# Leaky ReLU of attention scores as one ScalarE activation, with the loops written out

## The edit

The scaled copy on ScalarE becomes one parametric ReLU out of PSUM, and the VectorE maximum between the bank and the copy goes away, with its entries in VectorE's order. The row maximum and the next score matmuls then wait for ScalarE's semaphore. The counts of `top_ready` and `e_joined` change accordingly. All `Fori` loops, of both parts and of the DMA queue, become Python loops, so that their passes are written out as straight code.

```diff
-    (0, "expand", 0), (2, "statistics", 2), (2, "moments", 2), (0, "leaky", 0), (0, "maxima", 0),
-    (3, "inverse", 2), (2, "shift", 2), (3, "divide", 2), (0, "leaky", 1), (0, "maxima", 1),
-    (3, "statistics", 3), (0, "leaky", 2), (3, "moments", 3), (0, "maxima", 2), (0, "leaky", 3),
+    (0, "expand", 0), (2, "statistics", 2), (2, "moments", 2), (0, "maxima", 0),
+    (3, "inverse", 2), (2, "shift", 2), (3, "divide", 2), (0, "maxima", 1),
+    (3, "statistics", 3), (3, "moments", 3), (0, "maxima", 2), 
...
-            with engine.Fori(1, SETS) as it:
+            for it in range(1, SETS):
                 beats(it, NZ, False, False)
...
-            with engine.Fori(1, PAIRS) as it:
+            for it in range(1, PAIRS):
                 turns(it, 2 * L, False, False)
...
-                    nc.scalar.mul(score[:, Z, n % H, :], b0, SLOPE).then_inc(t_ready[Z], 1)
+                    nc.scalar.activation(score[:, Z, n % H, :], b0, ACT.Prelu, alpha=SLOPE).then_inc(t_ready[Z], 1)
...
                 elif name == "leaky":
 
+                    dve.wait_ge(e_joined[Z], at(it, K, K - 1))
+                    joined = score[:, Z, UE % H, :]
+                    V.scalar_tensor_tensor(out=joined, in0=joined, scalar=SLOPE, in1=joined, op0=ALU.mult,
+                                           op1=ALU.max).then_inc(e_joined[Z], 1)
+                elif name == "maxima":
                     if n == UE:
...
+                        dve.wait_ge(e_joined[Z], at(it, K, K))
                     else:
                         dve.wait_ge(t_ready[Z], at(it, U, n + 1))
-                        V.tensor_tensor(score[:, Z, n % H, :], b0, score[:, Z, n % H, :],
-                                        ALU.max).then_inc(top_ready[Z], 1)
-                elif name == "maxima":
-                    dve.wait_ge(top_ready[Z], at(it, 2 * U, 2 * n + 1))
                     V.tensor_reduce(top[:, Z, n, :], g4(score[:, Z, n % H, :]), AX.X, ALU.max).then_inc(top_ready[Z], 1)
...
-                        pe.wait_ge(top_ready[Z], at(it, 2 * U, 2 * n - 1))
+                        pe.wait_ge(t_ready[Z], at(it, U, n))
                     mm(b0, big_ident[:, :], mask[:, Z, m, :], start=True, stop=False)
```

More of the change, by code:

```diff
@@ L86 @@
     (3, "low_rows", 1), (0, "shift", 0), (2, "join", 3), (2, "leaky", 4), (2, "maxima", 4), (3, "expand", 1),
-    (1, "inverse", 0), (1, "divide", 0), (3, "leaky", 5), (3, "maxima", 5), (1, "statistics", 1),
+    (1, "inverse", 0), (1, "divide", 0), (3, "maxima", 5), (1, "statistics", 1),
     (1, "moments", 1), (2, "inverse", 1), (2, "divide", 1), (0, "low_rows", 0), (1, "shift", 1),
-    (0, "expand", 0), (2, "statistics", 2), (2, "moments", 2), (0, "leaky", 0), (0, "maxima", 0),
-    (3, "inverse", 2), (2, "shift", 2), (3, "divide", 2), (0, "leaky", 1), (0, "maxima", 1),
-    (3, "statistics", 3), (0, "leaky", 2), (3, "moments", 3), (0, "maxima", 2), (0, "leaky", 3),
+    (0, "expand", 0), (2, "statistics", 2), (2, "moments", 2), (0, "maxima", 0),
+    (3, "inverse", 2), (2, "shift", 2), (3, "divide", 2), (0, "maxima", 1),
+    (3, "statistics", 3), (3, "moments", 3), (0, "maxima", 2),
     (3, "shift", 3), (0, "maxima", 3),
@@ L403, in _ @@
                 sp.dma_start(edge_a_c[:, k:k + 1], edge_a[k].rearrange("(c o) -> c o", o=1)).then_inc(edge_in, 16)
-            with sp.Fori(1, PAIRS) as it:
+            for it in range(1, PAIRS):
                 for X in XS:
@@ L425, in _ @@
                 load_types(0, Z)
-            with sp.Fori(1, SETS) as it:
+            for it in range(1, SETS):
                 for Z in ZS:
@@ L480, in step @@
                     s = g4(score[:, Z, n % H, :])
-                    pool.wait_ge(top_ready[Z], at(it, 2 * U, 2 * n + 2))
+                    pool.wait_ge(top_ready[Z], at(it, U, n + 1))
                     nc.gpsimd.tensor_tensor(s, s, top[:, Z, n, :].unsqueeze(2).to_broadcast([P, G, P]),
@@ L756, in step @@
                     else:
-                        dve.wait_ge(e_joined[Z], at(it, K - 1, n - 1))
+                        dve.wait_ge(e_joined[Z], at(it, K, n - 1))
                     V.tensor_tensor(score[:, Z, UE % H, :], b1 if n % 2 else b0, score[:, Z, UE % H, :],
@@ L949, in step @@
                     if n == 3:
-                        pe.wait_ge(e_joined[Z], at(it, K - 1, 1))
+                        pe.wait_ge(e_joined[Z], at(it, K, 1))
                     b = b1 if n % 2 else b0
```

## The program it belongs to

```python
x = _layernorm(x + L0(x, adj))      # three steps of a gated graph network
x = _layernorm(x + L1(x, adj))      # graph attention, 4 heads
x = _layernorm(x + L2(x, adj))      # attention by edge type, 4 types
x = _layernorm(x + L3(x, adj))      # graph attention, 1 head
# L1, for each head (L3 is the same with one head and adj > 0):
logits = leaky_relu(s_src[:, :, None] + s_dst[:, None, :], 0.2)
logits = where(adj == 1, logits, -9e15)
out = softmax(logits, axis=2) @ f
# L2: alpha = leaky_relu of one of four scores, chosen by adj; softmax; times hidden
```

## Baseline

| what | before |
|---|---|
| time, median of three runs | 861.47 us |
| profiled execution, its own time | 852.52 us |
| its span | 850.8 us |
| busy: TensorE matmul / VectorE / ScalarE / GpSimd | 737.8 / 615.9 / 548.3 / 338.9 us |
| chain that ended last: PE / DVE / ACT / issue | 67 / 16 / 10 / 5% |
| L593, scaled copy out of PSUM, 80 of them | 592 to 594 ns each |
| L769, maximum with PSUM, 80 of them | 690 to 691 ns each |
| ScalarE table loads | 3 (L500, L533, L596), 1283 ns each |

### Profiler output for the unedited kernel

How to read it: one execution, slowest core, us unless ns; L and a number is a source line. 1 busy time by engine, 2 the same in 40 slices (tenths; PEclk the granted TensorE clock), 3 DMA queues, 4 the chain that set the end, 5 groups by cost and what they waited for, 6 DMA issues and landing times.

```text
span 850.8 us, 12566 instructions
## 1 busy us (share of the span) xinstructions
PE 737.8 (87%) x3937; PEld 577.3 (68%) x3977; DVE 615.9 (72%) x1669; ACT 548.3 (64%) x1115; POOL 338.9 (40%) x360
## 2 busy tenths in 40 slices
PE   5999999999999955798889889888988888898862
PEld 4777777777777733586677667667767766776651
DVE  4797888878888763256788767677876786776652
ACT  3676767767777644346677767676766686676532
POOL 0121212121222222245556646565665566555421
PEclk9999999999999985568799868898876997787765
DMA  4201202022020100000000002000002000000000
GB/s 108 75 26 50 74 0 74 1 73 74 0 74 18 31 13 0 13 13 2 12 13 14 1 13 64 4 10 13 12 0 62 13 12 1 12 13 0 13 13 25
DMA packets 45558, 22.11 MB, mean 26 GB/s; under 512 B 3153, under 2 KB 45521, under 8 KB 45521
## 3 DMA queue, kind: packets, MB, share of 16 engines
q1 hardware_dynamic: 44304, 21.70, 9.3%
q10 hardware_dynamic: 1216, 0.00, 0.1%
HBM read 17.51 MB, written 4.19 MB: 26 GB/s over the span
## 4 chain that ended last, share of the span: by engine, by line
PE 67%; DVE 16%; ACT 10%; issue 5%; POOL 1%; DMA 0%; SPq 0%; DVEq 0%; POOLq 0%; ACTq 0%
PE bank_a L831 5%; PE bank_b L831 5%; PE bank_a L833 4%; PE bank_b L833 4%; PE bank_a L832 4%; PE bank_b L832 4%; PE bank_a L837 4%; ACT x L562 3%; PE bank_b L837 3%; PE bank_b L899 3%; PE bank_a L915 2%; PE bank_b L938 2%; PE bank_b L915 2%; PE bank_a L938 2%; DVE score L769 2%
## 5 line engine op out<-in xcount | busy, mean ns | idle before, releaser
L482 POOL TENSOR_TENSOR score<-score,top 128x512 f32<-128x512 f32 x96 | 105.4, 1097 | 156.0 <-DVE top L773 155.7
L456 POOL TENSOR_TENSOR zh<-z_g,h_t 128x512 f32<-128x512 f32 x32 | 41.2, 1289 | 150.1 <-ACT z_g L539 150.1
L596 ACT ACTIVATE score<-score 128x512 f32<-128x512 f32 x96 | 61.0, 635 | 36.6 <-POOL score L482 36.5
L468 POOL TENSOR_TENSOR rstd<-ve,minus_half 128x4 f32<-128x4 f32 x64 | 68.6, 1072 | 5.0
L773 DVE TENSOR_REDUCE top<-score 128x4 f32<-128x512 f32 x96 | 65.2, 680 | 2.4
L562 ACT ACTIVATE x<-y,nmr,rstd 128x128 f32<-128x128 f32 x128 | 52.6, 483 | 11.3 <-DVE nmr L730 11.3
L456 POOL TENSOR_TENSOR zh<-z_g,x_t 128x512 f32<-128x512 f32 x16 | 20.7, 1293 | 95.8 <-ACT z_g L539 95.8
L769 DVE TENSOR_TENSOR score<-bank_a,score 128x512 f32<-128x512 f32 x40 | 27.6, 690 | 42.5 <-ACT score L593 42.5
L769 DVE TENSOR_TENSOR score<-bank_b,score 128x512 f32<-128x512 f32 x40 | 27.6, 691 | 40.5 <-ACT score L593 40.5
L527 ACT CAST h_hi<-h_t 128x512 fp32r<-128x512 f32 x32 | 19.8, 620 | 49.7 <-DVE h_t L695 49.7
L472 POOL TENSOR_TENSOR prob_t<-x_t,edge_a_c 128x512 f32<-128x512 f32 x48 | 49.2, 1039 | 0.7 <-ACT x_t L567 0.7
(11 more groups left out here) (225 smaller groups left out, 2359.6 us busy)
## 6 DMA issues: line engine op xcount, KB each, us to landing
x_in<-in_x SPq DMA_DIRECT2D x8, 512.0 KB, 3.9
typ_in<-in_adj SPq DMA_DIRECT2D x8, 512.0 KB, 5.2
y_all<-in_x SPq DMA_DIRECT2D x8, 512.0 KB, 6.2
typ_in<-in_adj SPq DMA_DIRECT2D x16, 256.0 KB, 3.4
out_x<-score SPq DMA_DIRECT2D x16, 256.0 KB, 2.3
w_raw<-in_L_gnn_w_ih SPq DMA_DIRECT2D x1, 192.0 KB, 2.9
w_raw<-in_L_gnn_weight SPq DMA_DIRECT2D x1, 192.0 KB, 3.2
w_raw<-in_L_gnn_w_hh SPq DMA_DIRECT2D x1, 192.0 KB, 3.3
```

Source lines behind the costliest of these rows:

```text
L456: nc.gpsimd.tensor_tensor(zh[:, X, :], z_g[:, X, :], old[:, X, :], ALU.mult).then_inc(zh_ready[X], 1)
L468: nc.gpsimd.tensor_tensor(rstd[:, Z, n, :], ve[:, Z, n, :], minus_half[:, :], ALU.pow).then_inc(ln_pool[Z], 1)
L482: nc.gpsimd.tensor_tensor(s, s, top[:, Z, n, :].unsqueeze(2).to_broadcast([P, G, P]), ALU.subtract).then_inc(sub_ready[Z], 1)
L596: nc.scalar.activation(score[:, Z, n % H, :], score[:, Z, n % H, :], ACT.Exp).then_inc(p_ready[Z], 1)
```

## Measured

The kernel now needs 3.7% less time.

The changed kernel took 817.73 us (median of ten runs) beside 851.88 us for the kernel before (ten runs): a ratio of 0.963, 95% interval 0.959 to 0.968, or 34 us less. Ratios leave out runs more than 1.5% above the fastest of the same kernel (the slow state), which the medians count. The profiled execution took 811.74 us, with a span of 810.0 us.

The account below looks back on a forecast made before the run. It looked to TensorE, busy 351 of 400 us in the steady stretch at clock 0.83, and its waits. About 12, 16 and 5 us sum to 33 us; 861 less 33 gives 828 us, range 800 to 850.

Parts of the forecast that it names:

- The time, 828 us in 800 to 850, and faster: Whole kernel: 828 us, range 800 to 850; chances 0.78 faster by over 2%, 0.15 within 2%, 0.07 slower by over 2%.
- forecast saving of 33 us: Second part: about 12 us of waits for the maximum, 16 us for expanded rows, about 5 us of loop turns.
- the second part of the kernel: From about 320 us on, where the change was said to act; the first part could give back little.
- TensorE's waits for that maximum: Second part: score matmuls wait only for ScalarE, so waits of 7.7 and 4.0 us on two banks go, about 12 us.
- 55 us less work ahead of them should take away about half: Steady stretch: 80 VectorE maxima removed, so TensorE's 32 us of waits for expanded rows fall by about 16 us.
- The loop's way back: Second part: VectorE idle 2.23 us at each of three loop turns; writing loops out saves about 5 us.
- Shorter idle stretches may also lift the granted clock: TensorE's granted clock, 0.83 in the mean from 400 to 800 us, might rise; no size given, left in the range.
- another function table: ScalarE's new function: up to 160 further table loads, 205 us, about 1,066 us; slower by over 2% had chance 0.07.

## Looking back

### Why the prediction came out right, and which of its steps did not

**The main cause.** The change gains mainly because TensorE keeps its high clock for longer. In the profiled runs TensorE was busy for 703.7 instead of 737.8 us with the same matmuls, 34.1 us less of a span that is 40.8 us shorter; its idle time fell by only 6.7 us, and its mean granted clock rose from 0.850 to 0.893. That the clock sets the time is shown by filling, which is 160 useless matmuls put ahead of TensorE's waits. It brought the kernel before from 838.8 us (median beside it on the same chip) to 820.2 us at a clock of 0.932. It brought the kernel before with its loops written out from a ratio of 1.016 to one of 0.956 (819.5 us), and the changed kernel only from 0.963 to 0.951 (814.1 us). A smaller part is the shorter path. Filled, on one chip, the kernels with the old and the new score chain took 819.5 and 814.1 us, 5.4 us apart; unfilled runs at an equal clock of 0.874, on different chips, took 838.8 us before and 823.7 and 823.9 us after, 15 us apart. From these two differences I estimate that the path has some 5 to 15 of the 34 us and the clock the rest.

**The time, 828 us in 800 to 850, and faster.** It came out at 817.7 us. The forecast saving of 33 us from 861 met the 34 us measured from 851.9, but the terms of that sum were not what made up the gain, so that the two meet is in large part luck. What was right is the place, the second part of the kernel and the score chain: the first part (40 to 320 us) has the same 268 to 269 us of TensorE work before and after.

**"TensorE's waits for that maximum should go: about 12 us."** They fell from 11.7 to 1.4 us. The waits of TensorE's transposes for the exponential rose from 9.6 to 15.5 us over the trace, though, so part may only have moved on. And with the next scores made to wait for VectorE's row maximum again, the changed kernel was as fast as without (816.8 us, ratio to before 0.950, interval 0.939 to 0.961).

**"55 us less work ahead of them should take away about half" of TensorE's waits for the rows that VectorE expands for the score matmuls, 16 us.** This step failed. From 400 to 800 us these waits went from 31.9 to 30.3 us, and with as much VectorE work put back, as a second row maximum, they were 31.7 us in a kernel of 816.0 us. They hardly follow VectorE's load: ahead of these rows VectorE itself waited longer after the change, for rows from ScalarE 20.7 instead of 14.2 us over the trace. A second error was to sum savings that are not additive. With the wait alone put back the ratio to before was 0.950 and with the work alone 0.971, so most or all of the gain was still there; with both put back it was gone (859.8 us, ratio 1.003). The same holds for the old kernel with only its loops written out, which has both in their old form (868.6 us, 1.016).

**The loop's way back, three times 2.23 us of idle VectorE, taken as about 5 us.** This step failed too. Writing out the loops alone made the kernel before slower, 868.6 us (ratio 1.016, interval 1.007 to 1.025): TensorE's idle time fell by 2.9 us, but its busy time rose by 19.0. Removing the maximum with the loops kept (and the leaky ReLU left out) gave 817.0 us, as little as the whole change. The slowness was the clock (0.821): with the 160 useless matmuls, the written-out kernel took 819.5 us, like the kernel before with its loops and these matmuls (820.2 us).

**"Shorter idle stretches may also lift the granted clock, which I leave in the range."** This was the main term, and it had no number; nor did TensorE stand idle much less in all (106.3 against 113.0 us). That the clock had something to give could be read: in the rows of the kernel before, the clock was 0.83 in the steady stretch while TensorE was busy for 88% of it.

**The rival: another function table, 205 us.** It did not come. With 80 parametric ReLUs between the exponentials there were three table loads in all, as before, and a parametric ReLU took 592 ns in the mean, as the scaled copy.

Open is why the change lifts the clock: one rhythm of narrow matmuls and waits lets it fall and a very similar one does not. With only its loops written out, the kernel before fell to the low level after 3.66 us of 33-column matmuls, with TensorE idle for 0.60 of the 13 us up to the fall; the changed kernel had the same 3.66 us and then a wait of 1.98 us at the high level. The parametric ReLU was not run inside the hardware loops.

### What to carry to other kernels

Where TensorE is the bound and its granted clock is below 1 in the steady stretch, compare its busy time for the same matmuls and its idle time apart, before summing waits: a change elsewhere may act through the clock alone. A cheap test is to fill the idle stretches with useless matmuls into a free bank; if the kernel gets faster although it does more, its low clock was costing time. Compare kernels run side by side on one chip, since the clock of one and the same kernel differs from run to run. And do not add up a removed wait and removed work on the engine waited for, until each is put back alone and both together.

### What the runs showed of the hardware that was not expected

- The same program before spread with its clock: 835.7 us at 0.880, 852.8 us at 0.850 and 862.5 us at 0.835, in three of its runs, on three chips.
- Added work sped a kernel up: with 160 more matmuls the kernel with its loops written out took 819.5 instead of 868.6 us (on two chips; 0.956 and 1.016 of the kernel before beside it), with the clock from 400 to 780 us at 0.98 instead of 0.78.
- The clock fell with hardly a pause ahead of it: after 13 us with TensorE idle for 0.60 us it was 0.61 for the next 17.7 us, with no wait above 2.4 us.
- A VectorE maximum with both operands in SBUF and a GpSimd multiplication that ran at the same time were both stretched at times, to 1567 ns instead of 693 and to 1599 ns instead of 1041; the row maximum, with one operand, stayed at 650 to 689 ns.
- Straight code instead of hardware loops brought nothing by itself here: without the maximum 817.7 us straight and 817.0 us in loops, with it 868.6 and 853.5 us.
